# Filter rows stored as 32 shifted copies for a Toeplitz convolution, with its gathers, matmuls and one square root moved

## The diff under test

The filter rows go to DRAM as 32 copies, copy s shifted by s elements, in four waves of stores. Partition p of a tile now reads one contiguous run of 20,608 bytes from copy p mod 32, at a multiple of 64 bytes. The second batch load of this stretch stands behind the first wave, the third behind all four waves and the first Toeplitz load. In the convolution ScalarE gathers VG; a wide matmul multiplies the high filter part by both value parts at once and a narrow one the low part by the high one (80 per group); ScalarE copies one half of the result and VectorE adds the other. In the output stage the reciprocal square root becomes an integer guess and three Newton steps on VectorE, and GpSimd only sends.

```diff
-            src = bass.AP(tensor=a.tensor, offset=a.offset + g * (CH * 2 * RW), ap=[[1, HP], [RW, 2 * CH], [1, TW + HP]])
+            src = bass.AP(tensor=scr["filt"].tensor, offset=scr["filt"].offset + ROWS_AT + g * RUN,
+                          ap=[[SHIFTS, HP // SHIFTS], [COPY, SHIFTS], [1, RUN + HP]])
...
+RUN = 2 * CH * TW
+SHIFTS = 32
+ROWS_AT = 128
+COPY = P * 2 * TW + 512
+WAVES = 4
...
+                def store_shifted(n):
+
+                    first, count = n * SHIFTS // WAVES, SHIFTS // WAVES
+                    place = lambda at, dims: bass.AP(tensor=scr["filt"].tensor, offset=scr["filt"].offset + ROWS_AT
+                                                     + first * (COPY - 1) + at, ap=dims)
+                    sp.dma_start(place(0, [[2 * TW, P], [COPY - 1, count], [1, 2 * TW]]),
+                                 fparts.rearrange("p h x -> p (h x)").unsqueeze(1).broadcast_to([P, count, 2 * TW])
+                                 ).then_inc(filt_stored, 16)
+                    sp.dma_start(place(P * 2 * TW, [[0, 1], [COPY - 1, count], [1, P]]),
+                                 fparts[0:1, 0:1, 0:P].broadcast_to([1, count, P])).then_inc(filt_stored, 16)
...
                 sp.wait_ge(frow_ready, 1)
-                sp.dma_start(scr["filt"], fparts).then_inc(consts_in, 16)
+                store_shifted(0)
                 load_u(3)
-                sp.wait_ge(consts_in, 16 * N_VEC_DMAS + 16)
+                for n in range(1, WAVES):
+                    store_shifted(n)
+                sp.wait_ge(filt_stored, 16 * 2 * WAVES)
+                sp.wait_ge(consts_in, 16 * N_VEC_DMAS)
                 for r in range(RING):
                     load_toeplitz(sp, r, r)
                     load_u(4 + r)
...
-                                for k, v in PARTS:
-                                    last = pe.matmul(pY[r][:, c, B * d:], toep[:, r, c, k, x0 - P * d:x0 - P * d + P],
-                                                     VG[:, r, v, c, 0:B * (TB - d)],
+                                pe.matmul(pY[r][:, c, :, B * d:], toep[:, r, x0:x0 + P], VG[:, r, c, :, 0:n],
+                                          start=d == 0, stop=False)
+                                last = pe.matmul(pY[r][:, c, 1, B * d:], toep[:, r, x0 + TW:x0 + TW + P],
+                                                 VG[:, r, c, 0, 0:n], start=False, stop=d == TB // 2)
...
+                def join(g):
+                    y = Y[:, :, CH * g:CH * g + CH]
+                    dve.wait_ge(y_half, g + 1)
+                    nc.vector.tensor_tensor(y, pY[g % RING][:, :, 0, :].rearrange("p c n -> p n c"), y, ALU.add
+                                            ).then_inc(y_ready, 1)
...
+                def gather(g):
+                    for h in range(2):
+                        last = act.activation(VG[:, g % RING, :, h, :],
+                                              VT[:, h, :, :, CH * g:CH * g + CH].rearrange("p j b c -> p c (j b)"), ACT.Copy)
+                    last.then_inc(vg_ready, 1)
...
-                pool.tensor_tensor(rstd, sm[:, 2, :], power[:].broadcast_to([P, N]), ALU.pow).then_inc(nm_ready, 1)
-                pool.wait_ge(nm_ready, 2 * b + 1)
-                if b:
-                    pool.wait_ge(xn_ready, 2 * b)
-                pool.tensor_tensor(sm[:, 3, :], sm[:, 4, :], rstd, ALU.mult).then_inc(nm_ready, 1)
...
+                rstd, t2 = rows_of(b)[:, :, C_RSTD], sm[:, 4, :]
+                c.link(nc.vector.tensor_scalar(rstd.bitcast(I32), var.bitcast(I32), -0.5, 1597463007.0, ALU.mult, ALU.add))
+                for _ in range(3):
+                    c.link(nc.vector.tensor_tensor(t2, rstd, rstd, ALU.mult))
+                    c.link(nc.vector.scalar_tensor_tensor(t2, t2, -0.5, var, ALU.mult, ALU.mult))
+                    c.link(nc.vector.scalar_tensor_tensor(rstd, t2, 1.5, rstd, ALU.add, ALU.mult))
+                nc.vector.scalar_tensor_tensor(sm[:, 3, :], total, -0.5, rstd, ALU.mult, ALU.mult).then_inc(nm_ready, 1)
```

More of the change, by code:

```diff
@@ L36 @@
 RING = 4
-RW = 768
 TW = 640
 HP = P // 2
+RUN = 2 * CH * TW
[3 more added lines that the diff above has]
+WAVES = 4
 FREE = 512
@@ L335, in build_mixer_out @@
         keepers, oh, run = sb("keepers", [P, NE, J1], BF16), sb("oh", [P, NE, J1], BF16), sb("run", [P, NE, J1], BF16)
-        idx, power = sb("idx", [P, NT], I32), sb("power", [P, 1])
+        idx = sb("idx", [P, NT], I32)
         pZ, pO, pX, pL, pC = ps("pZ", [P, L]), ps("pO", [P, L]), ps("pX", [P, L]), ps("pL", [P, FREE]), ps("pC", [P, FREE])
         pL, pC = (p[:, 0:N * NE].rearrange("p (j e) -> p j e", e=NE) for p in (pL, pC))
-        (w_landed, filled, parts_ready, z_ps, z_ready, o_ps, rows_ready, chain, v_ready, nm_ready, xn_ready, xt_ps, xt_ready,
+        (w_landed, filled, parts_ready, z_ps, z_ready, o_ps, rows_ready, chain, nm_ready, xn_ready, xt_ps, xt_ready,
          lg_ps, small, expin, exped, onehot, count_ps, slots_ready, sent, stored) = (sem(x) for x in (
-             "w_landed filled parts_ready z_ps z_ready o_ps rows_ready chain v_ready nm_ready xn_ready xt_ps xt_ready "
+             "w_landed filled parts_ready z_ps z_ready o_ps rows_ready chain nm_ready xn_ready xt_ps xt_ready "
              "lg_ps small expin exped onehot count_ps slots_ready sent stored").split())
@@ L372, in _ @@
             pool.memset(keepers[:], 1.0).then_inc(filled, 1)
-            pool.memset(power[:], -0.5).then_inc(filled, 1)
-            pool.wait_ge(filled, 6)
+            pool.wait_ge(filled, 5)
             for k in range(3):
                 pool.memset(ones3[32 * k:32 * k + 1, :], 1.0).then_inc(filled, 1)
-            pool.wait_ge(filled, 9)
+            pool.wait_ge(filled, 8)
             pool.memset(keepers[:, :, 0:1], 0.0).then_inc(filled, 1)
@@ L382, in _ @@
             pool.wait_ge(keep["cleared"], N_FILLS + 32)
-            def deviation(b):
-                pool.wait_ge(v_ready, b + 1)
-                rstd = rows_of(b)[:, :, C_RSTD]
-                pool.tensor_tensor(rstd, sm[:, 2, :], power[:].broadcast_to([P, N]), ALU.pow).then_inc(nm_ready, 1)
-                pool.wait_ge(nm_ready, 2 * b + 1)
-                if b:
-                    pool.wait_ge(xn_ready, 2 * b)
-                pool.tensor_tensor(sm[:, 3, :], sm[:, 4, :], rstd, ALU.mult).then_inc(nm_ready, 1)
             def send(b, tiles):
@@ L404, in _ @@
             for b in range(B):
[L405 to L410, removed]
                 send(b, range(N))
@@ L416, in norm @@
             def norm(b):
-                act.wait_ge(nm_ready, 2 * b + 2)
+                act.wait_ge(nm_ready, b + 1)
                 for h in range(2):
@@ L490, in _ @@
             pe.wait_ge(w_landed, 32)
-            pe.wait_ge(filled, 10)
+            pe.wait_ge(filled, 9)
             pe.wait_ge(parts_ready, 7)
@@ L520, in constants3 @@
                 c.link(nc.vector.tensor_tensor(part[2][:], rest[:], part[1][:], ALU.subtract))
-                dve.wait_ge(filled, 6)
+                dve.wait_ge(filled, 5)
                 for k in range(3):
@@ L559, in stats @@
                 if b:
-                    dve.wait_ge(nm_ready, 2 * b)
+                    dve.wait_ge(xn_ready, 2 * b)
                 c.wait()
@@ L565, in stats @@
                 nc.vector.tensor_scalar(rows_of(b)[:, :, C_MEAN], total, 0.5, None, ALU.mult)
-                nc.vector.tensor_scalar(sm[:, 4, :], total, -0.5, None, ALU.mult)
                 c.link(nc.vector.scalar_tensor_tensor(gap, gap, 0.25, gap, ALU.mult, ALU.mult))
-                nc.vector.scalar_tensor_tensor(var, var, 1.0 / D, gap, ALU.mult, ALU.add).then_inc(v_ready, 1)
+                c.link(nc.vector.scalar_tensor_tensor(var, var, 1.0 / D, gap, ALU.mult, ALU.add))
+                rstd, t2 = rows_of(b)[:, :, C_RSTD], sm[:, 4, :]
[5 more added lines that the diff above has]
+                nc.vector.scalar_tensor_tensor(sm[:, 3, :], total, -0.5, rstd, ALU.mult, ALU.mult).then_inc(nm_ready, 1)
             top, first = sm[:, 5, :], sm[:, 6, :]
@@ L627, in build_mixer @@
         VT = sb("VT", [P, 2, TB, B, D], F16)
-        toep = sb("toep", [P, RING, CH, 2, TW + HP], F16)
+        toep = sb("toep", [P, RING, RUN + HP], F16)
         ascale = keep["ascale"]
@@ L632, in load_toeplitz @@
         def load_toeplitz(eng, g, r):
-            a = scr["filt"]
-            src = bass.AP(tensor=a.tensor, offset=a.offset + g * (CH * 2 * RW), ap=[[1, HP], [RW, 2 * CH], [1, TW + HP]])
+            src = bass.AP(tensor=scr["filt"].tensor, offset=scr["filt"].offset + ROWS_AT + g * RUN,
+                          ap=[[SHIFTS, HP // SHIFTS], [COPY, SHIFTS], [1, RUN + HP]])
             p = HP * (r % 2)
-            eng.dma_start(toep[p:p + HP, r].rearrange("p c h x -> p (c h) x"), src).then_inc(toep_landed[r], 16)
+            eng.dma_start(toep[p:p + HP, r], src).then_inc(toep_landed[r], 16)
         def fill_toeplitz(r):
-            tiles = toep[:, r].rearrange("p c h x -> p (c h) x")
             if r % 2:
```

(72 more changed lines are left out.)

## The computation

```python
# u: (8, 1024, 128) after a layer norm; k: (128, 1024), a filter made by a small network of sines
up = (u @ w_in + b_in).transpose(0, 2, 1)
uc = short_depthwise_conv(up, sf_w, 3 taps)[..., :l] + sf_b
x0, x1, v = jnp.split(uc, 3, axis=1)
v = v * x1
y = irfft(rfft(v, n=2*l) * rfft(k, n=2*l), n=2*l)[..., :l]     # causal convolution, one filter per channel
v = y + v * filt_bias
x = x + ((v * x0).transpose(0, 2, 1) @ w_out + b_out)
x = x + ffn(layernorm(x))        # 16 experts, capacity 512, softmax gate, one-hot slots
x = x + recurrent_block(layernorm(x))
x = x + ffn(layernorm(x))
```

## Baseline

| | |
|---|---|
| time, median of 3 runs | 1339.02 us (1334.33 to 1339.55) |
| profiled execution: its time, its span | 1336.81 us, 1335.0 us |
| busy over the span | PE 995.0 us, DVE 982.5 us, ACT 679.0 us, POOL 494.5 us |
| 65 to 208 us, batches ahead of the convolution | DVE busy 121.53 us, ACT 80.19 us, PE 65.72 us, DMA share 0.69, 122 GB/s |
| 208 to 317 us, convolution | PE busy 68.65 us, DVE 67.28 us, ACT 9.54 us, POOL 0, DMA share 0.88, 159 GB/s |
| 317 to 400 us, first part of the output stage | PE busy 57.27 us, DVE 55.15 us, POOL 45.65 us, ACT 27.71 us |

### One profiled run, no edit

One profiled execution on the slowest core, in us unless ns is written; L12 is line 12 of the kernel. 1 busy time (PEld: TensorE's weight loads), 2 busy tenths in 40 slices (PEclk: granted clock), 3 DMA queues, 4 the chain that ended last, 5 costly groups with the idle time before them and its releaser, 6 DMA issues. The chain is left out here.

```text
span 1335.0 us, 21031 instructions
## 1 busy us (share of the span) xinstructions
PE 995.0 (75%) x6233; PEld 789.2 (59%) x6233; DVE 982.5 (74%) x2691; ACT 679.0 (51%) x1124; POOL 494.5 (37%) x397
## 2 busy tenths in 40 slices
PE   3353535665775499909999999999999999728995
PEld 1132225655764377607877777777777777616773
DVE  5889877554675399745778787877887887647994
ACT  2464651000443499916555555455545455207994
POOL 0354652000577257741112232323122223230777
PEclk9676766677766699959999999999999999958998
DMA  2083944995422433420001111000000000025331
GB/s 70 9 180 81 189 64 90 198 198 135 146 75 64 161 101 107 154 63 9 16 9 33 33 32 31 28 8 28 28 27 27 29 20 19 19 63 185 98 96 47
DMA packets 121452, 99.11 MB, mean 74 GB/s; under 512 B 8417, under 2 KB 108590, under 8 KB 121384
## 3 DMA queue, kind: packets, MB, share of 16 engines
q1 hardware_dynamic: 112252, 85.96, 27.0%
q0 software_dynamic: 8192, 11.90, 2.8%
q10 hardware_dynamic: 940, 0.54, 0.2%
HBM read 69.05 MB, written 34.47 MB: 78 GB/s over the span
## 5 line engine op out<-in xcount | busy, mean ns | idle before, releaser
L1554 POOL TENSOR_TENSOR b_sf<-b_h,b_sk 128x512 f32<-128x512 f32 x64 | 87.8, 1373 | 384.1 <-DVE b_h L1787 384.0
L1580 PE MATMUL b_pH<-b_xih,b_Wh_high 128*128 128x512 f32 x256 | 106.0, 414 | 25.1 <-DVE b_bb L1779 25.1
L1223 POOL DMA_INDIRECT x<-e_o,e_token x64 | 84.0, 1313 | 57.6 <-DVE e_o L1369 35.6
L1580 PE MATMUL b_pH<-b_xih,b_Wh_low 128*128 128x512 f32 x256 | 101.6, 397 | 0.0
L1580 PE MATMUL b_pH<-b_xil,b_Wh_high 128*128 128x512 f32 x256 | 101.2, 395 | 0.0
L1082 PE MATMUL pY<-VG,toep 128*128 128x64 f16 (+4 forms) x1920 | 68.7, 202 | 43.6 <-DVE VG L1067 36.2
L1360 DVE TENSOR_TENSOR e_htl<-e_hf,e_hth 128x512 fp32r<-128x512 f32 x128 | 85.9, 688 | 19.9 <-ACT e_hth L1309 19.8
L1580 PE MATMUL b_pZ<-b_xih,b_Wz_high 128*128 128x512 f32 x256 | 100.0, 390 | 0.0
L1580 PE MATMUL b_pZ<-b_xih,b_Wz_low 128*128 128x512 f32 x256 | 99.7, 390 | 0.0
L1580 PE MATMUL b_pZ<-b_xil,b_Wz_high 128*128 128x512 f32 x256 | 99.6, 389 | 0.0
L1223 POOL DMA_INDIRECT out<-e_o,e_token x64 | 78.3, 1223 | 56.3 <-DVE e_o L1369 37.6
(11 more groups left out here) (279 smaller groups left out, 2982.5 us busy)
## 6 DMA issues: line engine op xcount, KB each, us to landing
toep<-filt_rows SPq DMA_DIRECT2D x16, 1408.0 KB, 16.9
slots<-empty SPq DMA_DIRECT2D x2, 4224.0 KB, 38.4
w1f<-in_L_ffn_W SPq DMA_DIRECT2D x32, 256.0 KB, 3.0
w2f<-in_L_ffn_W SPq DMA_DIRECT2D x32, 256.0 KB, 2.9
e_rows<-slots SPq DMA_DIRECT2D x2, 3696.0 KB, 13.6
U<-in_L_attn_a_u SPq DMA_DIRECT2D x8, 512.0 KB, 4.2
o_rows<-in_L_attn_a_u SPq DMA_DIRECT2D x8, 512.0 KB, 4.7
x<-o_rows SPq DMA_DIRECT2D x8, 512.0 KB, 3.2
```

Of the source, the lines that this page charges most:

```text
L1223: pool.indirect_dma_start(out=out, out_offset=bass.IndirectOffsetOnAxis(ap=token[:, par, j:j + 1], axis=0), in_=O[:, par, j, :], in_offset ...
L1554: pool.tensor_tensor(SF[:, m, :], H[:, par, m, :], SK[:, par, m, :], ALU.add).then_inc(s_done, 1)
L1580: last = pe.matmul(dst, w[i], x[j], start=start and n == 0, stop=stop and n == len(PARTS) - 1)
```

## On the chip

Change in run time: +24.5%.

The changed kernel takes 1663.16 us (median of 4, 1660.63 to 1675.53) against 1337.47 us before on the same chip: a ratio of 1.245 (95% interval 1.239 to 1.251).

What follows compares the result with a forecast made beforehand. The prediction took the convolution to be bound by its Toeplitz loads: -38 us there, +26 for the stores, +2 in the output stage, sum -10, about 1329 us, shaded to 1328 us, range 1298 to 1364.

Steps and rivals of the forecast that it cites:

- The convolution is bound by its Toeplitz loads: Convolution before the change: VectorE idles 3.1 us for each load before its 2.82 us fill; groups are 7.28 us apart.
- The aligned runs go at about the rate of another large read: Convolution: aligned 1288 KB loads at about 278 GB/s, 4.7 us per group instead of 7.28; stage 71 us instead of 109.
- The stores cost 26 us: Ahead of the convolution: storing 32 copies, 10.5 MB at 220 GB/s, takes 48 us and delays the batches; 26 us lost.
- The rival that I named as the strongest: Stores at odd 2-byte offsets write at only 130 GB/s, 81 us, kernel about 1361 us; slower overall had chance 0.30.
- VectorE gets time back while it waits: Ahead of the convolution: while VectorE waits, GpSimd finishes work that otherwise slows it, worth some 7 us.
- The batch loads behind the Toeplitz loads: After the stores come one Toeplitz load and a batch load; VectorE's batch lands at about 125 us instead of 92.3.
- The output stage loses 2 us: Output stage: GpSimd drops from 12.5 to 10.2 us a batch, VectorE sets the pace at about 13; 2 us lost.
- 80 matmuls, ScalarE's gathers and VectorE's added half stay under the pace: Convolution: VectorE's 2.82 us fill plus about 0.7 us added half, 80 matmuls and ScalarE stay under the 4.7 us group.

## Afterwards

### Why the prediction was wrong

The forecast was 1328 us, 10 us less than before; the kernel takes 1663 us, 326 us more. The main cause of the outcome is one number in the access pattern of the Toeplitz load, the transfer that reads the shifted filter rows back from DRAM. Its source is ordered 2 x 32 x run, its outermost dimension has size 2, and the load runs on 2 of the 16 DMA engines: share 12.5%, 54 GB/s, 24.5 us for each group of 8 channels instead of 7.28. With each load cut into two whose outermost dimension is 32, nothing else changed, the rate is 209 GB/s and the kernel takes 1343.5 us. With an outermost dimension of 2 put into a kernel that has neither the 32 copies nor the alignment, it takes 1615.3 us instead of 1335.6.

Point by point:

- **The convolution is bound by its Toeplitz loads.** Right, before and after: VectorE waits for them in both. But before they kept all 16 engines busy, at 198 GB/s, and in the changed kernel they do not.
- **The aligned runs go at about the rate of another large read, 278 GB/s, so 4.7 us a group and 38 us less.** This is the step that failed. I took a rate from a transfer of another shape and looked at the length and the alignment of the runs only. How the new pattern is dealt out over the engines was in the diff (`[SHIFTS, HP // SHIFTS]` comes first, and that is 2) and I did not read it. In place of 4.7 us a group took 24.5, and the convolution became 240 us longer (349 against 109) rather than 38 shorter. Even on 16 engines the rate is not 278 GB/s but 209, since each load writes only 64 partitions: written to all 128, loads ran at 431 GB/s. The convolution then takes 94 us, a gain of 15 us; the loads have 9% fewer bytes and a higher rate (209 GB/s against 198). The alignment earns nothing that matters: 6.20 us a group with it, 6.28 without.
- **The stores cost 26 us.** Counted too high. They took 32 us and not 48, and with each load cut into two the batch behind them was taken up at 108 us and not at 125; the convolution started 8.6 us later than before (216.6 against 208.0) and 9.7 us later than in a run that stores one copy instead of 32 (206.9). Writing from 128 partitions in runs of 2,560 bytes, most of them off any multiple of 64 bytes, went at 326 GB/s or more. The rival that I named as the strongest, slow stores at odd offsets, did not occur. That VectorE gets time back while it waits, 7 us in the forecast, fits: with each load cut into two it waited 20.6 us for batches, but its busy time ahead of the convolution fell from 121.5 to 111.2 us for the same work. Small operations that run long beside GpSimd became shorter, one of them from 2.16 to 1.60 us on average. That GpSimd is what makes them long is argued; no run took it away.
- **The batch loads behind the Toeplitz loads.** I saw that order, but counted one Toeplitz load, at a few us. On two engines a load held up SyncE's queue for up to 42 us and the batch load behind it on those engines, and VectorE waited 121.8 us for batches. That is the other part of the loss: 228 us instead of 143 ahead of the convolution.
- **The output stage loses 2 us, as VectorE becomes the pace at about 13 us a batch.** The mechanism was right, the size too small, and the sum does not follow: 13 us against GpSimd's 12.5 would be 4 us over eight batches, not 2. VectorE needs 13.70 us a batch, so 1.2 us more; over eight batches that is 9.6 us, and the stage grew by 9.2 us (138.0 us against 128.8 with the reciprocal square root alone put back on GpSimd).
- **80 matmuls, ScalarE's gathers and VectorE's added half stay under the pace.** Right. With all of that in place and the load cut into two, VectorE still waited 2.7 us for nearly every load.

So where did the expected gain go? With the loads on 16 engines the sum is: convolution -15, start of the convolution +8.6 (208.0 to 216.6), output stage +10, behind it +3: +7 us, and the measured difference is +6.8 us. The forecast had -38, +26 and +2. So even with all 16 engines the kernel loses 6.8 us where the forecast gains 10, and that 1343.5 us lies within 16 us of 1328 is luck: a gain counted 23 us too high stood against a store counted 17 us too high. The part of the change that paid is the new convolution with long runs; with one unaligned copy instead of 32, and the reciprocal square root back on GpSimd, the kernel takes 1322.3 us against 1339.1 (0.988). The 32 copies, which the change was built around, only cost.

Open: how much of the 15 us in the convolution comes from the bytes, how much from the longer runs and how much from the matmuls and gathers in their new places was not tried apart; since the loads set the pace before and after, I ascribe it to the loads, which is argued and not shown. Open too is why the first loads on two engines moved only 28 GB/s, and what the code behind the output stage, the same in all runs, owes its differences of some 10 us to.

### What to carry to other kernels

When a diff touches a transfer's access pattern, read its outermost dimension on both sides before its run length or its alignment: it decides how many of the 16 engines work, and a DMA share of 0.13 at a constant rate is the sign of two. Then look at how many partitions the transfer touches, since 64 of them took half the rate of 128 (209 against 431 GB/s). A load that waits in a queue also delays everything issued behind it, so count what stands behind a transfer at its worst rate, not only its best.

### What the runs showed of the hardware

- One DMA engine moved 27 GB/s when only two were in use (54 GB/s at a share of 12.5%), 27 GB/s when 16 wrote to 128 partitions (431 GB/s) and 13 GB/s when 16 wrote to 64 partitions (209 GB/s). The busy share was full in both of the last, so the share does not tell an engine at its full rate from one that is held at its target. A packet of 20 KB took 0.77 us in the first two cases and 1.6 us in the third. The first loads on two engines took 1.57 us a packet too (28 GB/s at a share of 0.12).
- A transfer on two engines held up what stood behind it: SyncE took up to 42.4 us to issue the next load, and a batch load issued at once moved 896 of its 1,024 packets and got the others some 47 us later.
- Reads of 20,608 bytes at any multiple of 2 bytes and at multiples of 64 bytes differed by 1% in the time of a group (6.28 and 6.20 us), both into 64 partitions; into 128 partitions reads of 20,480 bytes at any multiple of 2 bytes ran at 431 GB/s.
- Two nested dimensions that are contiguous are joined before they reach the engines: cutting a run into 16 pieces in the pattern changed the number of packets by one, and all 1,024 of 20,608 bytes stayed.
